# One column of ones instead of 64 for the column sums on TensorE

### What does this kernel compute?

```python
x = x + attn(_layernorm(x), w_qkv, w_dense)     # x: (8, 2048, 4096)
x = x + ffn(_layernorm(x), W_up, gate_w, expert_bias, lora_A, lora_B)

# attn: 32 query heads, 8 key/value heads, head size 128, causal
qkv = q @ w_qkv.T
scores = jnp.einsum('bskgd,btkd->bkgst', qh, kh) * scale   # masked causally
probs = jax.nn.softmax(scores, axis=-1)
attn = jnp.einsum('bkgst,btkd->bskgd', probs, vh) ; attn @ w_dense.T

# ffn: x @ W_up.T plus the rank-8 LoRA delta of the expert with the largest gate logit
```

### What was edited?

The stationary operand of the three column-sum matmuls becomes `onc`, a [128, 1] tile of ones, in place of `onc64`, [128, 64]. The output is one partition instead of 64, and the second of the two output places moves from partition 64 to partition 32, in the layer norm and in attention; their readers follow. The stores to `dscr` and its read-back are now ordered by a buffer of their own, `dscrB`.

```diff
-        onc64 = E(nc.sbuf_tensor("onc64", [128, 64], BF16))
...
+        dscrB = Buf()
...
                                lambda e, r=x_ap, hh=h, s=(c == 0), t=(c == NCH - 1):
-                               e.matmul(psC[0:64, hh * 512:(hh + 1) * 512], onc64[:, :],
+                               e.matmul(psC[0:1, hh * 512:(hh + 1) * 512], onc[:, :],
...
-                               e.matmul(psC[64:128, hh * 512:(hh + 1) * 512], onc64[:, :],
+                               e.matmul(psC[32:33, hh * 512:(hh + 1) * 512], onc[:, :],
...
-                       lambda e: e.tensor_scalar(rows[0:1, 1024:2048], psC[64:65, :],
+                       lambda e: e.tensor_scalar(rows[0:1, 1024:2048], psC[32:33, :],
...
                                lambda e, p=pt_ap, s=(tc == 0), t=(tc == ntc - 1), gg=g:
-                               e.matmul(psD[64 * (gg % 2):64 * (gg % 2) + 64, 0:512],
-                                        onc64[:, :], p,
+                               e.matmul(psD[32 * (gg % 2):32 * (gg % 2) + 1, 0:512],
+                                        onc[:, :], p,
...
                                denr[0:1, (gg % 2) * 512:(gg % 2) * 512 + 512],
-                               psD[64 * (gg % 2):64 * (gg % 2) + 1, 0:512]),
+                               psD[32 * (gg % 2):32 * (gg % 2) + 1, 0:512]),
...
                            e.dma_start(out=dscr[h:h + 1, s * 512:(s + 1) * 512],
                                        in_=denr[0:1, (gg % 2) * 512:(gg % 2) * 512 + 512]),
-                           reads=(denrB[g % 2],), dma=True)
+                           reads=(denrB[g % 2],), writes=(dscrB,), dma=True)
...
                lambda e: e.dma_start(out=fa[0:32, :], in_=dscr[:, :]),
+               reads=(dscrB,),
                writes=(dallB, faxB[0], faxB[1]), dma=True)
```

More of the change, by code:

```diff
@@ L192, in build @@
         gaB, identB, bfB, biasB = Buf(), Buf(), Buf(), Buf()
-        oncB, onrB, onc64B = Buf(), Buf(), Buf()
+        oncB, onrB = Buf(), Buf()
         rowB = [Buf() for _ in range(4)]
@@ L230, in build @@
         P.emit("vector", lambda e: e.memset(onc[:, :], 1.0), writes=(oncB,))
-        P.emit("vector", lambda e: e.memset(onc64[:, :], 1.0), writes=(onc64B,))
         P.emit("vector", lambda e: e.memset(onr[:, :], 1.0), writes=(onrB,))
@@ L261, in ln_phase @@
                                lambda e, r=x_ap, hh=h, s=(c == 0), t=(c == NCH - 1):
-                               e.matmul(psC[0:64, hh * 512:(hh + 1) * 512], onc64[:, :],
+                               e.matmul(psC[0:1, hh * 512:(hh + 1) * 512], onc[:, :],
                                         r[:, hh * 512:(hh + 1) * 512], start=s, stop=t,
                                         skip_group_check=True),
-                               reads=AH(col, col + ST) + [onc64B],
+                               reads=AH(col, col + ST) + [oncB],
                                writes=(psCh[h],))
@@ L268, in ln_phase @@
                                lambda e, r=sq_ap, hh=h, s=(c == 0), t=(c == NCH - 1):
-                               e.matmul(psC[64:128, hh * 512:(hh + 1) * 512], onc64[:, :],
+                               e.matmul(psC[32:33, hh * 512:(hh + 1) * 512], onc[:, :],
                                         r[:, hh * 512:(hh + 1) * 512], start=s, stop=t,
                                         skip_group_check=True),
-                               reads=(stgB[c % 2], onc64B),
+                               reads=(stgB[c % 2], oncB),
                                writes=(psCh[h],))
```

### What did one profiled run look like?

How to read it: one execution, slowest core, us unless ns; L and a number is a source line. 1 busy time by engine, 2 the same in 40 slices (tenths; PEclk the granted TensorE clock), 3 DMA queues, 4 the chain that set the end, 5 groups by cost and what they waited for, 6 DMA issues and landing times.

```text
span 5240.8 us, 58619 instructions; the slowest of 8 cores (5199.5 to 5240.8 us)
## 1 busy us (share of the span) xinstructions
PE 4532.1 (86%) x22576; PEld 1910.3 (36%) x22576; DVE 736.1 (14%) x1280; ACT 1133.7 (22%) x1908; POOL 76.3 (1%) x137
## 2 busy tenths in 40 slices
PE   3799999999884688998999549999999439999999
PEld 0244444444881122222222114444444124444444
DVE  2600000000001221111111340010100450000010
ACT  4100000000113566666666300000000500000000
POOL 0000000000000000000000000000000000000000
PEclk7799999999997999999999759999999759999999
DMA  7222222222224101001000124444445704444443
GB/s 116 58 54 57 61 59 53 59 61 59 38 42 134 54 18 47 12 13 42 10 10 10 51 87 103 109 109 106 109 113 116 137 1 106 114 106 113 108 112 96
DMA packets 176606, 374.66 MB, mean 71 GB/s; under 512 B 32272, under 2 KB 65040, under 8 KB 161680
## 3 DMA queue, kind: packets, MB, share of 16 engines
q0 software_dynamic: 33280, 152.12, 16.5%
q1 hardware_dynamic: 143056, 218.81, 12.9%
HBM read 413.53 MB, written 109.31 MB: 100 GB/s over the span
## 4 chain that ended last, share of the span: by engine, by line
PE 74%; DMA 17%; DVE 4%; ACT 2%; issue 2%; DVEq 1%; ACTq 0%; SPq 0%; POOLq 0%
PE psB L592 14%; PE psA L592 12%; PE psA L369 10%; PE psB L369 10%; PE psD L502 8%; PE psA L510 4%; DMA fa<-xt 4%; PE psB L510 4%; PE psC L476 4%; DMA x1scr<-fa 3%; DMA arena<-xt 2%; DMA arena<-ascr 2%; PE psC L405 2%; PE psD L405 2%; PE psD L476 2%
## 5 line engine op out<-in xcount | busy, mean ns | idle before, releaser
L592 PE MATMUL psB<-arena 128*128 128x512 bf16 x4096 | 906.2, 381 | 39.0 <-DVE fa L617 38.9
L592 PE MATMUL psA<-arena 128*128 128x512 bf16 x4096 | 898.7, 380 | 0.0
L502 PE MATMUL psD<-arena,onc 128*64 128x512 bf16 x1280 | 512.2, 400 | 145.2 <-ACT arena L482 87.4
L592 PEld LDWEIGHTS psB<-arena 128*128 128x128 bf16 x4096 | 398.1, 98 | 539.7 <-issue 74.1
L592 PEld LDWEIGHTS psA<-arena 128*128 128x128 bf16 x4096 | 399.2, 98 | 491.9 <-issue 18.9
L369 PE MATMUL psB<-arena 128*128 128x512 bf16 x2560 | 567.0, 381 | 8.2 <-DVE arena L333 8.2
L490 DVE TENSOR_TENSOR arena<-arena 128x512 bf16<-128x512 bf16 x512 | 217.7, 425 | 2498.9 <-ACT arena L482 2495.1
L482 ACT ACTIVATE arena<-psC 128x512 bf16<-128x512 f32 x896 | 520.0, 595 | 215.4 <-PE psC L476 209.8
L369 PE MATMUL psA<-arena 128*128 128x512 bf16 x2560 | 563.3, 381 | 0.0
L476 PE MATMUL psC<-arena 128*128 128x512 bf16 x896 | 322.1, 383 | 80.4 <-DMA arena<-qscr 80.4
L257 ACT ACTIVATE arena<-arena 128x1024 bf16<-128x1024 bf16 x128 | 128.2, 1048 | 1176.6 <-DMA arena<-x1scr 1118.9
(11 more groups left out here) (71 smaller groups left out, 1734.6 us busy)
## 6 DMA issues: line engine op xcount, KB each, us to landing
arena<-w POOLq DMA_DIRECT2D x112, 1024.0 KB, 8.4
fa<-xt SPq DMA_DIRECT2D x128, 256.0 KB
x1scr<-fa SPq DMA_DIRECT2D x128, 256.0 KB
fa<-x1scr SPq DMA_DIRECT2D x128, 256.0 KB
out<-fa SPq DMA_DIRECT2D x128, 256.0 KB
arena<-xt POOLq DMA_DIRECT2D x8, 2048.0 KB, 15.4
qscr<-arena SPq DMA_DIRECT2D x64, 256.0 KB
arena<-qscr SPq DMA_DIRECT2D x16, 1024.0 KB
```

The lines of the kernel that those rows point to most:

```text
L502: e.matmul(psD[64 * (gg % 2):64 * (gg % 2) + 64, 0:512], onc64[:, :], p, start=s, stop=t, skip_group_check=True),
L592: e.matmul(p[:, hh * 512:(hh + 1) * 512], l, r, start=s, stop=t, skip_group_check=True),
```

### What were the times without the change?

| | |
|---|---|
| two timed runs, us | 5230.73 and 5562.25 (median 5396.49) |
| profiled execution, us | 5242.27 (span 5240.8; cores 5199.5 to 5240.8) |
| PE matmul busy | 4532.1 us, 86% |
| ScalarE busy | 1133.7 us, 22% |
| VectorE busy | 736.1 us, 14% |
| chain that ended last | PE 74%, DMA 17%, DVE 4%, ACT 2%; L502 8% |
| L502 denominator matmuls | x1280, 512.2 us busy |
| L262 and L269 layer norm sums | x256 each, 106.3 and 100.3 us busy |
| mean granted TensorE clock | 0.938 to 0.941 on the cores |

### What was predicted before the run?

TensorE was taken to set attention's pace, 0.87 us a tile of keys. Half of a possible 33 us, taken as 15 us, off the 5,230.73 us run gave 5,215 us, range 5,175 to 5,310 us.

### Faster or slower?

Change in run time: -0.36%.

| | before | changed |
|---|---|---|
| median of all timed runs, us | 5233.88 | 5216.14 |
| fastest run, us | 5225.12 | 5206.65 |
| ratio to before, 95% interval | 1 | 0.9964 (0.9954 to 0.9975) |
| profiled execution: span, cores, us | 5240.8 (5199.5 to 5240.8) | 5212.3 (5185.5 to 5212.3) |
| attention, first to last head, median of 8 cores, us | 1301.0 | 1284.0 |

The change saves 0.36%, about 19 us (0.0036 x 5234). Some executions of every kernel are some per cent longer, with the cores of one die at a lower granted clock; every ratio leaves them out, and for the kernel with 32 columns, profiled in such an execution, stage times and rows are of the four cores of its other die.

What follows compares the result with a forecast made beforehand.

Steps and rivals of the forecast that it cites:

- 1280 x 0.026 = 33 us: Attention's denominator matmuls: the saving if the shorter weight load of all 1280 is fully exposed; nothing if it hides.
- about half, 15 us: Attention: the saving taken for the smaller weight load, between 33 us if all exposed and nothing if hidden.
- The gaps of 0.1 us into and out of the narrow shape: Attention, around each denominator matmul: about 0.1 us each way for the shape unlike its neighbours', expected to stay.
- The layer norms: Their ones matmuls wait for ScalarE's squares or the input, so they were to move by a few us.
- The ordering of the scratch: Denominator scratch: the sync queue waits where it already waits; at most one transfer of about 2 us added.
- The rival, a lower clock from fewer active columns: Attention: tile some 1.3 us instead of 0.87, kernel near 5,700 or 5,350 us; chance of over 2% slower 0.18.

### Why was the prediction right, and where it was only half sure?

**The main cause: 27 ns less per tile, because one column of ones is loaded in place of 64, and that load stands open where the matmul shape changes.** On TensorE in attention, the time from the denominator matmul to the value matmul behind it fell from 336 to 309 ns; every other step in a steady tile stayed. With 32 columns of ones in attention it took 322 ns. So the step is 309, 322 and 336 ns for 1, 32 and 64 columns: 13/31 = 0.42 and 14/32 = 0.44 ns a column, about one cycle of the 2.4 GHz level (0.417 ns) for each, and the granted clock of the stretch is 0.98. With one column put in attention alone the ratio to before was 0.9966 (0.9949 to 0.9983), against 0.9964 (0.9954 to 0.9975) for the whole change, so attention carries the gain that can be told.

**The size.** The forecast worked out 1280 x 0.026 = 33 us if the columns' load is always exposed and nothing if it hides in the gap, and took about half, 15 us, without a row that said which half. (Its 0.106 us for the load of 64 columns is the mean over all 1280 loads on the page; the row it names has 0.11.) About 19 us came off. The share can be read from the trace: the first denominator matmul of a head has waited for its exponential, and the step behind it was 309 ns already; the last three tiles of a head go by ScalarE and VectorE, and take 2.06 us from the last score to the last value matmul before and after. Attention runs in four stages of 32 heads, with 4, 8, 12 and 16 tiles to a head; that leaves 0, 4, 8 and 12 tiles of a head, together 24 x 32 = 768 of the 1280 tiles, and 768 x 0.027 = 20.7 us. The last three stages measured 2.7 + 6.5 + 10.0 = 19.2 us, and with one column in attention alone 2.5 + 7.6 + 10.4 = 20.5 us; the first varies more from core to core than it could gain. That half came near the truth was luck: in a steady tile none of the 27 ns hides in the gap, and what is lost is lost at the two ends of each head.

**The gaps of 0.1 us into and out of the narrow shape were forecast to stay, and stayed.** The step into the denominator matmul is 309 ns with 64, 32 and 1 columns. With 128 columns of ones, the shape of the neighbours, it fell to 216 and the step out to 215, attention took 157 us less, and the kernel took 5078.1 us, ratio 0.9705 (0.9651 to 0.9759). Between two 64-column matmuls of the layer norm there is no gap either (0.22 us from start to start). The gap is therefore 309 - 216 = 93 ns each way, and the exit of before was 93 + 27. The forecast read 0.1 us for the way out as well, measured against the 0.23 us behind the value matmul; of the 120 ns over 216, 93 stayed. The value matmul behind a narrow one is followed after 226 ns instead of 216, 10 ns that the runs don't explain. The Trainium skill's page "TensorEngine Tiling (Array Packing)", section "Key Properties", says that changing the tiling mode drains TensorE; these steps agree with it if narrow ones count as another mode, and put 93 ns on each change here; that a drain fills these 93 ns no run shows. The Trainium skill's page "TensorE: Matmul & The Clock Gate", section "LDWEIGHTS (loading the stationary operand)", says that a load costs its columns over 1.2, in ns, whatever the rows; that would be 53 ns for 64 columns. Here the part that goes with the columns agrees with it at half clock (from 0.13 to 0.08 us in the layer norm, on top of 79 ns that stay with one column); at full clock the load went from 106 to 79 ns and the step from 336 to 309, half of the page's figure, and the measurement decides.

**The layer norms were expected to move by a few us at most.** With attention's part alone the ratio is the same, so nothing of theirs can be told. The stretch behind attention, which holds the second layer norm, doesn't settle it: 2283 us before, 2290 after, 2279 with one column in attention alone and 2283 with 128 columns in attention and the layer norms as after (medians of the cores).

**The ordering of the scratch was priced at up to 2 us.** From the last denominator copy to the reciprocal behind the read-back it is 5.9 to 6.4 us on the cores before, 6.0 to 6.4 with attention's part alone, and 6.8 to 7.0 after: 0.7 us, once. Attention itself took 1284.0 us with the ordering and 1280.2 us without it, but 3.5 us of that lie in the first stage, and this stage is as short with 32 and 128 columns, where the ordering is in place (162.0 and 161.9 us against 162.0), so no cost of the ordering shows there.

**The rival, a lower clock from fewer active columns, didn't come.** In the window from 2050 to 2350 us the granted clock is 0.98 before and after, the 2.4 GHz level nearly throughout. Had it fallen, all steps would have grown; the one from the value to the score matmul stayed at 226 ns. The price put on this rival was too low: three streams of 0.43 us are 1.29 us by themselves, and with the two gaps a slowed tile would take about 1.5 us instead of the 1.3 us of the forecast, as an estimate from the steps of before.

### What carries over to other kernels?

A column sum by a ones matmul between full matmuls is not paid by its own stream alone: here it cost 93 ns on the way in, and 93 ns plus the time of its columns on the way out. If the sum has to be narrow, one column was the cheapest here; but first try it as wide as its neighbours, which here saved nine times as much (157 us of attention against 17). And count a saving per tile only over tiles that TensorE paces: the end of a head that waits for an exponential or a mask product gives it back.

### What did the runs show of the hardware that was not expected?

The cost of the stationary columns is not monotonic. 1, 32 and 64 columns of ones among 128-column matmuls give a step of 309, 322 and 336 ns, and 128 columns give 215. The recorded loads are 79, 92 and 106 ns long, and 97 ns with 128 columns. In the timeline with 128 columns the load of the next matmul starts with the current one, so it runs under it (core 2):

```profile
2400.05 0.38 PE L503 MATMUL psD<-arena,onw 128*128 128x512 bf16 x1
2400.05 0.10 PEld L511 LDWEIGHTS psB<-arena 128*128 128x128 bf16 x1
2400.27 0.38 PE L511 MATMUL psB<-arena 128*128 128x512 bf16 x1
```

With a narrow denominator matmul in front, the value matmul's load and the value matmul start together (both at 2410.85 us on the slowest core before, both at 2403.40 after), so this load isn't hidden under the narrow matmul. A narrow matmul whose data came late paid nothing for its 64 columns: its load starts in the wait, 0.03 us ahead of it (2411.27, the matmul at 2411.30), and the step behind it was 309 ns. Two narrow matmuls with different output places run at the same time: in the layer norm before, one with its output at partition 64 and one at partition 0 both start at 92.44 us, and the next two at 92.66 and 92.69.
